# Moving the first of four value-product parts to stand with the other three

## The diff under test

PV0 moves, in each of the four kinds of slot, from behind B1 to just ahead of PV1. No operation is added, removed or changed, and nothing else changes place against its neighbours.

```diff
         SLOT = {
-            0: "SR A0 B0 B1 PV0 B2 A1 B3 mT mE A2 B4 mW AR XL B5 A3 B6 V B7 A4 B8 out B9 PV1 PV2 PV3 mR B10 A5 B11 OT RC ON",
-            1: "SR A0 B0 B1 PV0 B2 A1 B3 mT mE A2 B4 mW B5 A3 B6 B7 A4 ln2 B8 B9 PV1 PV2 PV3 mR rs2 B10 A5 B11 OT RC zn ON",
-            2: "SR A0 B0 B1 PV0 B2 A1 B3 mT mE A2 zT B4 mW B5 A3 ln B6 B7 A4 LG B8 B9 PV1 PV2 PV3 mR rs1 B10 A5 LGa B11 OT RC xn ON",
-            3: "SR A0 B0 B1 PV0 B2 A1 B3 mT mE A2 xT B4 mW B5 A3 Q B6 B7 A4 Ql B8 B9 PV1 PV2 PV3 K mR B10 A5 Kl ST B11 OT RC ON",
+            0: "SR A0 B0 B1 B2 A1 B3 mT mE A2 B4 mW AR XL B5 A3 B6 V B7 A4 B8 out B9 PV0 PV1 PV2 PV3 mR B10 A5 B11 OT RC ON",
+            1: "SR A0 B0 B1 B2 A1 B3 mT mE A2 B4 mW B5 A3 B6 B7 A4 ln2 B8 B9 PV0 PV1 PV2 PV3 mR rs2 B10 A5 B11 OT RC zn ON",
+            2: "SR A0 B0 B1 B2 A1 B3 mT mE A2 zT B4 mW B5 A3 ln B6 B7 A4 LG B8 B9 PV0 PV1 PV2 PV3 mR rs1 B10 A5 LGa B11 OT RC xn ON",
+            3: "SR A0 B0 B1 B2 A1 B3 mT mE A2 xT B4 mW B5 A3 Q B6 B7 A4 Ql B8 B9 PV0 PV1 PV2 PV3 K mR B10 A5 Kl ST B11 OT RC ON",
         }
```

## The program it belongs to

```python
h = layernorm(x)
q, k, v = split(einsum('bsd,ndh->bnsh', h, W_qkv))
attn = softmax(q @ k.T / sqrt(8) + causal_mask)        # 512 x 512 for each of 16 heads
out = (attn @ v).reshape(B, -1, S)                      # the value product
x = x + einsum('bds,nhd->bsd', out, W_out)
x = x + experts(layernorm(x))                           # top 2 of 8; not touched by the change
```

## The kernel as it stood

| | |
|---|---|
| time, median of 3 | 1434.04 us (1432.34 to 1434.96) |
| the profiled execution, its time and its span | 1435.66 us, 1433.9 us |
| TensorE busy | 1172.3 us, 82% of the span |
| VectorE, ScalarE, GpSimd busy | 69%, 55%, 58% |
| 60 to 820 us (attention part and a little behind it), TensorE busy | 697.50 of 760 us, granted clock 0.98 |
| the same stretch, VectorE, ScalarE, GpSimd busy | 499.04, 415.33, 391.64 us |
| value product (line 395), first and last start | 69.6 and 797.7 us |

### One profiled run, no edit

One profiled execution on the slowest core, in us unless ns is written; L12 is line 12 of the kernel. 1 busy time (PEld: TensorE's weight loads), 2 busy tenths in 40 slices (PEclk: granted clock), 3 DMA queues, 4 the chain that ended last, 5 costly groups with the idle time before them and its releaser, 6 DMA issues. The chain is left out here.

```text
span 1433.9 us, 29064 instructions
## 1 busy us (share of the span) xinstructions
PE 1172.3 (82%) x8884; PEld 873.8 (61%) x8886; DVE 982.4 (69%) x2578; ACT 787.0 (55%) x1788; POOL 825.0 (58%) x1489
## 2 busy tenths in 40 slices
PE   2799999999989999999989308798888888898840
PEld 1465566556655655666655207697877877787830
DVE  4676677666666667667765399587766676677759
ACT  1265555555555555555555228686666666676620
POOL 1254455445544555545545590378888888888850
PEclk9999999999999999999999658899999999999975
DMA  3323333343234433443331250011111111111229
GB/s 81 101 89 115 110 111 95 118 118 115 81 114 118 118 86 107 120 123 112 88 112 44 67 139 0 22 40 43 40 39 40 40 39 38 40 44 39 42 74 306
DMA packets 141012, 120.67 MB, mean 84 GB/s; under 512 B 71016, under 2 KB 100976, under 8 KB 140912
## 3 DMA queue, kind: packets, MB, share of 16 engines
q1 hardware_dynamic: 129392, 96.33, 23.2%
q0 software_dynamic: 9216, 18.89, 4.8%
q10 hardware_dynamic: 2304, 4.20, 0.8%
HBM read 71.12 MB, written 48.23 MB: 83 GB/s over the span
## 5 line engine op out<-in xcount | busy, mean ns | idle before, releaser
L530 DVE TENSOR_REDUCE neg_max<-sa 128x2 fp32r<-128x1024 f32 (+3 forms) x384 | 391.0, 1031 | 236.8 <-PE sa L369 236.7
L471 ACT ACTIVATE probs<-st 128x384 f32<-128x384 f32 (+1 forms) x768 | 378.7, 525 | 287.6 <-PE st L382 282.9
L311 POOL TENSOR_SCALAR_AFFINE_SELECT probs<-probs 128x128 f32<-128x128 f32 (+1 forms) x768 | 245.5, 330 | 264.3 <-ACT probs L471 253.7
L382 PE MATMUL st<-q_stack,k_pad 128*128 128x256 f32 (+2 forms) x1024 | 323.6, 390 | 27.4 <-DMA q_stack<-max_scratch 20.7
L382 PEld LDWEIGHTS st<-q_stack,k_pad 128*128 128x128 f32 x1024 | 169.1, 190 | 132.1 <-ACT probs L471 74.8
L365 PE MATMUL sa<-k_pad,q_stack 128*128 128x256 f32 (+2 forms) x1024 | 242.1, 338 | 9.2 <-DMA k_pad<-k_scratch 5.8
L999 POOL DMA_INDIRECT xg<-xn_scratch,from_row x144 | 168.8, 1173 | 94.1 <-DVE from_row L1142 50.9
L1012 POOL DMA_INDIRECT y_scratch<-z,to_row x144 | 163.7, 1136 | 35.9 <-issue 35.5
L395 PE MATMUL pv<-probs,v_aug 128*32 128x512 f32 (+3 forms) x2048 | 165.9, 441 | 15.7 <-DVE o_t L543 13.7
L365 PEld LDWEIGHTS sa<-k_pad,q_stack 128*128 128x128 f32 x1024 | 157.7, 191 | 29.0 <-DVE neg_max L530 7.5
L1046 PE MATMUL up<-xt_hi,w_cur 128*128 128x256 f32 x576 | 171.8, 298 | 3.6 <-ACT xt_hi L1107 2.8
(11 more groups left out here) (174 smaller groups left out, 1616.9 us busy)
## 6 DMA issues: line engine op xcount, KB each, us to landing
q_stack<-q_scratch SPq DMA_DIRECT2D x64, 256.0 KB, 2.8
k_pad<-k_scratch SPq DMA_DIRECT2D x256, 64.0 KB, 2.5
q_scratch<-q_hi SPq DMA_DIRECT2D x16, 512.0 KB, 3.1
k_scratch<-k_hi SPq DMA_DIRECT2D x16, 512.0 KB, 2.8
y<-y_scratch SPq DMA_DIRECT2D x16, 512.0 KB, 5.9
q_scratch<-q_lo SPq DMA_DIRECT2D x17, 256.0 KB, 3.5
k_scratch<-k_lo SPq DMA_DIRECT2D x17, 256.0 KB, 3.4
x_row<-L_attn_x SPq DMA_DIRECT2D x16, 256.0 KB, 3.2
```

The costliest lines, as they stand in the source:

```text
L311: pool.affine_select(out=blk, in_=blk, compare_op=ALU.is_ge, fill=0.0, base=0, pattern=[[0, w], [1, P]], channel_multiplier=-1).then_inc(m ...
L382: last = nc.tensor.matmul(st[:, t % 2, at:at + w], k_pad[:, G * g + j, kk * P:(kk + 1) * P], q_stack[:, g, S - w:S], start=True, stop=True)
L471: nc.scalar.activation(probs[:, n % 2, j, lo:lo + w], st[:, k % 2, at:at + w], ACT.Exp).then_inc(exp_done, 1)
L530: V.tensor_reduce(neg_max[:, n % 2, heads[0]:heads[-1] + 1, i], scores[:, :, 0:(i + 1) * P], AX.X, ALU.max, negate=True).then_inc(sa_read, 1)
```

## A guess before measuring

TensorE was taken to bound the attention part's 64 slots; 16 x 0.55 + 32 x 0.25 = 17 us, less a few us of absorbed waits, gave about +13 us: 1447 us, range 1430 to 1462.

## Measured

Slower: a run takes 1.1% more time than it did.

With the first part of the value product late, the kernel takes 1448.13 us (median of 9 runs, 1443.75 to 1452.25) against 1432.79 us for the kernel before in the same comparison (10 runs): a ratio of 1.011, 95% interval 1.0092 to 1.0128. It is slower by about 15 us. The profiled execution of after has a span of 1445.0 us.

The account below looks back on a forecast made before the run.

Parts of the forecast that it names:

- The part costs 1.02 us again when it stands late: Late block of the value product: the moved first part finds no gap to fill there and costs its full 1.02 us.
- A slot of kind 2 gains 0.46 us at its start and grows by 0.55: Slot of kind 2: B2 starts 0.46 us earlier, the late part costs 1.02 us, so the slot grows about 0.55 us.
- Kind 0 roughly even: Slot of kind 0: B2 comes 1.2 us earlier against 1.02 us later on; the next slot's wait mostly swallows changes.
- Kinds 1 and 3 some 0.25 us longer each: Slots of kinds 1 and 3: taken to lie between kinds 0 and 2, some 0.25 us longer each, 32 x 0.25.
- Waits that the longer slots absorb take a few us: Attention slots: a few us come off the 17 us sum because longer slots absorb waits.
- the sum of +13 us: Whole kernel: 17 us from the attention slots, less a few us for absorbed waits, about +13 us.
- The strongest way to the other side: Late parts: hidden TensorE gaps halve the 1.02 us, starts gain about 0.7 us, kernel near 1422 us; chance of faster 0.2.

## Looking back

### Why the prediction was right in its sum, and where it missed

The forecast was 1447 us, slower, and 1448.13 us was measured, against 1432.79 before. The main cause was the one that was argued: TensorE is the engine that is nearly never free, the late place holds no gap, and the early place was worth less to empty than the part costs late. In every kind of slot the late block grew by 0.86 us. The start of the slot gave back less in three of the four kinds (0.41, 0.62 and 0.72 us in kinds 1, 2 and 3; 1.22 in kind 0, of which 0.21 was lost again), since the third score product B2 must wait for the exponential of the first, B0, and comes 1.25 us behind it at best.

Two experiments show it. With the part computed both early and late, the kernel took 44.6 us more than before; with the early one removed, 28 us came back. And with the late block kept but the step A1 (scores for the maxima of a later group) put between B1 and B2, so that TensorE has work while the exponential of B0 runs, the kernel took 1430.49 us against 1431.36 for the kernel before: filling that empty place gives the whole loss back.

Point by point:

- *The part costs 1.02 us again when it stands late.* Mis-sized: it costs 0.86 us. 1.02 was the distance from its first load to the next step's in the early place. In the late place the block of four parts took 2.29 us, that of three 1.43.
- *A slot of kind 2 gains 0.46 us at its start and grows by 0.55.* Mis-sized: it gains 0.62 and grows by 0.21 us. The slot that was read was not a typical one. In it the early part had waited 0.36 us and B2 came 1.68 us behind B0; in ten of the fourteen slots of this kind the part waited 0.46 us and B2 came 1.88 us behind. The first exponential was put at half of the pair's 1.08 us, or 0.54; it takes 0.60, a smaller error and to the other side.
- *Kind 0 roughly even.* Right, though two terms cancelled: 10.92 became 10.76 us. B2 came 1.22 us sooner, as put, and the late block cost 0.86 in place of 1.02, but 0.21 us went into the next wait, for the reduction of A0. Whether the slot behind swallows such a change can't be read from one so small. (The 1.06 us that the part was said to wait are the idle time of its weight load; TensorE's products stood still for 0.74 us there.)
- *Kinds 1 and 3 some 0.25 us longer each.* Kind 3 grew by 0.14 us. Kind 1 was put too low: it grew by 0.57 us in this pair of executions and by 0.27 in another pair, of two kernels whose slots up to 60 have the same two orders. It does not lie between kind 0 (-0.16 us) and kind 2 (+0.21). Its B0 mostly waits for the row of maxima to land, and by then the transpose that empties the result bank is done (in slot 53 it had ended 0.32 us ahead of the early part), so emptying the place gains only 0.41 us (B0 to B2 1.66 us before, 1.25 after) against 0.86 late.
- *Waits that the longer slots absorb take a few us.* Not clearly shown: the wait for the maxima fell from 20.7 to 16.3 us in this pair of executions, but from 17.7 to 16.9 in that other pair. Where every slot grew, with the part in both places, it did fall, to 9.3 us.
- *Not foreseen:* the end of the attention part. In slots 61 and 62, which have no A steps, the granted clock was 0.66 and 0.85 in place of 1.00, and they took 21.63 us in place of 16.59. With the part moved in those two slots alone, the kernel took 2.3 us more at an unchanged clock of 1.00; with it moved everywhere but there, the kernel took 1443.52 us, and slot 62 still ran at 0.84. So moving the part in these slots costs something, but what lowers the clock there stays open.

The terms that were too high (kind 2, kind 3) and those that were too low or missing (kind 1, slots 61 and 62) about cancelled. That the sum of +13 us came out so near the +15.3 us measured is luck; that it has the right sign follows from the mechanism.

The strongest way to the other side was that half of the late cost hides in gaps while each start gains about 0.7 us. The gain was near that: 1.01, 0.41, 0.62 and 0.72 us by kind, 0.69 in the mean. But no part of the late cost hid: in slots of kinds 0, 2 and 3 the second computation of the part added 0.85 to 0.86 us, the whole of it.

The Trainium skill, in Perfetto Trace Analysis, section "Identifying Performance Opportunities", advises to find the gaps on the engine that limits and the semaphore that each of them waits for. Here one such wait was taken away, that of the early part for the transpose (13.7 us in all before, 0.3 after), and the wait of the next step in the same place, for the exponential, rose from 4.8 to 35.6 us.

### What to carry to other kernels

When work is moved away from a wait, ask which wait stands right behind it: what is gained is not the time of the work, nor its wait, but the distance to the next thing that is not ready. On the engine that limits, work belongs where that engine would stand still anyway, and it need not be the work that stood there first; here A1 filled the place as well as the value product had (1430.49 us against 1431.36). Computing a piece of work in both places measures the price of the one and the worth of the other separately. And a slot that is read for an estimate should be compared with others of its kind first.

### What the runs showed of the hardware

The granted clock of TensorE can fall although no single wait is long. In slot 61 after the change, in the 3.50 us ahead of the fall (785.38 to 788.88), TensorE was busy 2.71 us by the profile, and no weight load had waited longer than 0.67 us. Then the clock went from 1.00 to 0.50, the lower of its two levels (1.2 of 2.4 GHz), and the value product of 32 instructions took 4.50 us where the same block took 2.36 at 1.00. In the kernel with the first part of the value product late in these two slots alone, TensorE was busy 2.72 of 3.50 us over the same steps of slot 61 (771.94 to 775.44), with no wait over 0.64, and the clock stayed at 1.00. The Trainium skill, in TensorE: Matmul & The Clock Gate, section "What's actually happening", says that the clock follows how busy the engine has been recently, and that the place where it changes varies from run to run. That it can fall in one execution and not in another at the same place agrees with these two; no run here shows what decides between them.

One exponential of 128x512 takes 0.60 us by itself, but two in a row start 0.49 us apart (both together 1.08 to 1.09): the step that waits for the first has to reckon with the 0.60, and in a slot of kind 2 after the change B2's load came 0.64 us after that exponential's start (328.19 to 328.83).
